# A fused attention and mixture-of-experts layer: routed experts computed on blocks of expert-sorted rows instead of densely, with three of four mixes and the routing moved into the attention

## What was changed

The routed experts are no longer computed for all rows. After routing, each row's position among the rows that chose the same expert is found with matmuls of 0/1 matrices (`count`), and each of the 2048 x 2 choices is scattered by an indirect DMA (128 rows each) into a DRAM array sorted by expert, in which every expert begins a new block of 128 rows. There are always 47 blocks (32 full ones and 15 for the rounding up), in 12 groups of 4. A group is loaded, transposed, split, multiplied with its experts' up weights (the expert is read from a register), squared, transposed, split, multiplied with the down weights, scaled by the row's weight while it is copied out of PSUM, and scattered to DRAM by one indirect DMA a block. At the end both arrays of 2048 result rows are loaded and added. The 4 shared quarters still run for every row, in one sweep before the groups.

The mixes of batches 0 to 2 run inside the attention, one every eight steps, and their routing on VectorE in its last three steps; batch 3's mix and routing run beside the shared quarters. The router's logits are plain float32 matmuls (16 columns) and the scores come from an exponential. The row maxima of a step are turned by one transpose in place of four. The exponentials' buffers and the order of the value products change with it. The products of the shared down weights have rows as stationary operand (256 columns, 48 matmuls a batch).

```diff
+def norm_rows(act, D, K, b):
+
+    act.wait_ge(K.scales_ready, b + 1)
+    act.wait_ge(K.heads_normed, D.TB * (b + 1))
+    for t in range(D.TB):
+        act.activation(rows_of(D, K, b)[:, t, 0:D.E], entry(K.x_sb, b * D.TB + t), ACT.Identity,
+                       bias=K.shift[:, t:t + 1], scale=K.rstd[:, t:t + 1]).then_inc(K.rows_normed, 1)
...
+def copy_plain(act, D, K, ps, b):
+
+    if b < D.B - 1:
+        act.wait_ge(K.rows_turned, b + 1)
+    else:
+        act.wait_ge(K.turned, b + 1)
+    for c in range(D.KC):
+        act.copy(plain_T(D, K, c), ps[c]).then_inc(K.plain_copied, 1)
...
+def exp_logits(act, D, K, ps, b):
+
+    act.wait_ge(K.logits_done, b + 1)
+    act.activation(K.score[:, b * D.TB:(b + 1) * D.TB, :].rearrange("p t e -> p (t e)"),
+                   ps[:, 0:D.TB * D.NE], ACT.Exp, scale=-1.0).then_inc(K.logits_exped, 1)
...
+def logits(pe, D, K, ps, b):
+
+    pe.wait_ge(K.plain_copied, D.KC * (b + 1))
+    for t in range(D.TB):
+        for c in range(D.KC):
+            ins = pe.matmul(ps[:, t * D.NE:(t + 1) * D.NE], plain_T(D, K, c)[:, t * P:(t + 1) * P], K.rw_T[:, c, :],
+                            start=c == 0, stop=c == D.KC - 1)
+    ins.then_inc(K.logits_done, 1)
...
+        def mix_at(stage):
+
+            return {G * b + G + 1 + stage: b for b in range(FIRST)}
+
+        HEADS, ROWS_AT, LOGITS = mix_at(2), mix_at(3), mix_at(4)
+        MEAN = mix_at(1)
+        SQUARE = mix_at(0)
+        ROUTE = STEPS - 3
...
-                for t in range(TB):
-                    ins = pe.transpose(M.ps_turn[0][0:2 * SH, t * P:(t + 1) * P],
-                                       M.neg_max2[:, i % 2, t].bitcast(F32).rearrange("p b h g -> p (b h g)"),
-                                       K.ident[:, :])
-                ins.then_inc(M.m_turned, 1)
+                pe.transpose(M.ps_turn[0][0:2 * SH * TB, 0:P],
+                             M.neg_max2[:, i % 2].bitcast(F32).rearrange("p b h g t -> p (b h g t)"),
+                             K.ident[:, :]).then_inc(M.m_turned, 1)
...
+            def fill_rows(j):
+
+                first, n = 3 * j, min(3, D.NB - 3 * j)
+                sp.dma_start(S.sorted[first * P:(first + n) * P, :].rearrange("(p r) e -> p r e", p=P),
+                             K.zeros_b[:, :].bitcast(F32).unsqueeze(1).to_broadcast([P, n, D.RW])).then_inc(K.filled, 16)
...
+                if i >= ROUTE:
+                    if i == ROUTE:
+                        dve.wait_ge(K.consts_set, D.CONSTS)
+                        dve.wait_ge(K.tables_set, 4)
+                        dve.wait_ge(K.router_loaded, 32)
+                        dve.wait_ge(K.logits_exped, FIRST)
+                    route(dve, D, K, R, steps, 0, FIRST * TB, i - ROUTE)
...
+            def load_sorted(g):
+                n = group_blocks(g)
+                if g >= 3:
+                    sp.wait_ge(routed[g % 3], 64 * (g // 3))
+                sp.dma_start(M.rows[:, g % 3, 0:n], S.sorted[4 * g * P:(4 * g + n) * P, :].rearrange(
+                    "(s p) e -> p s e", p=P)).then_inc(sorted_loaded[g % 3], 16)
...
+            sp.wait_ge(M.scattered, 16 * 2 * NT)
+            for g in range(NG):
+                load_sorted(g)
+            for j in range(3):
+                blocks = sum(group_blocks(g) for g in range(j, NG, 3))
+                sp.wait_ge(routed[j], 16 * blocks)
+            for b in range(B):
+                for k in range(2):
+                    first = k * B * T + b * T
+                    sp.dma_start(found_rows(b, k).rearrange("p (t e) -> p t e", e=E),
+                                 S.routed[first:first + T, :].rearrange("(t p) e -> p t e", p=P)
+                                 ).then_inc(found_loaded[2 * b + k], 16)
+            for b in range(B):
+                sp.wait_ge(M.combined, 2 * (b + 1))
+                sp.dma_start(S.out[b].rearrange("(t p) e -> p t e", p=P), entries(K.x_sb, b * TB, TB)
+                             ).then_inc(M.out_stored, 16)
+            sp.wait_ge(M.out_stored, 16 * B)
...
+            def scatter(k, first, n):
+                for b in range(first, first + n):
+                    for t in range(TB):
+                        at = b * TB + t
+                        pool.indirect_dma_start(
+                            out=S.sorted, out_offset=bass.IndirectOffsetOnAxis(ap=M.pos[:, k, at:at + 1], axis=0),
+                            in_=rows_of(D, K, b)[:, t], in_offset=None).then_inc(M.scattered, 16)
...
+            for g in range(NG):
+                for s in range(group_blocks(g)):
+                    if s == 0:
+                        pool.wait_ge(M.evicted_a, g + 1)
+                    if s == 2:
+                        pool.wait_ge(M.evicted_d, g + 1)
+                    pool.indirect_dma_start(
+                        out=S.routed, out_offset=bass.IndirectOffsetOnAxis(
+                            ap=M.rows[:, g % 3, s, E + 1:E + 2].bitcast(U32), axis=0),
+                        in_=y[g % 2][:, s], in_offset=None, bounds_check=2 * B * T - 1, oob_is_err=False
+                    ).then_inc(routed[g % 3], 16)
...
+            def rectify(g):
+                n = group_blocks(g) * P
+                act.wait_ge(M.hidden_done, g + 1)
+                act.activation(M.relu[:, g % 2, 0:n], M.ps_h[g % 2][:, 0:n], ACT.Relu).then_inc(M.rectified, 1)
+                act.wait_ge(M.rectified, g + 1)
+                if g >= 2:
+                    act.wait_ge(M.turned_mid, g - 1)
+                act.activation(M.act[:, g % 2, 0:n], M.relu[:, g % 2, 0:n], ACT.Square).then_inc(M.squared, 1)
...
+            def evict_a(g):
+                act.wait_ge(M.out_done, g + 1)
+                if g >= 2:
+                    act.wait_ge(routed[(g - 2) % 3], 64 * ((g - 2) // 3 + 1))
+                for s in range(2):
+                    ins = act.activation(y[g % 2][:, s], M.ps_o[0][:, s * E:(s + 1) * E], ACT.Copy,
+                                         scale=M.rows[:, g % 3, s, E:E + 1])
+                ins.then_inc(M.evicted_a, 1)
...
+            for b in range(B):
+                rows = entries(K.x_sb, b * TB, TB).rearrange("p t e -> p (t e)")
+                for k in range(2):
+                    dve.wait_ge(found_loaded[2 * b + k], 16)
+                    if k:
+                        dve.wait_ge(M.combined, 2 * b + 1)
+                    dve.tensor_tensor(rows, rows, found_rows(b, k), ALU.add).then_inc(M.combined, 1)
...
+            def down(b):
+                pe.wait_ge(M.low_done, NS * b + NS)
+                if b:
+                    pe.wait_ge(M.shared_added, 2 * b)
+                for t in range(TB):
+                    for n in range(NS):
+                        ins = matmul3(pe, M.ps_o[t // 2][:, (t % 2) * E:(t % 2 + 1) * E],
+                                      [M.act_hl[:, low, n, t * P:(t + 1) * P] for low in range(2)],
+                                      [w[:, n, E:2 * E] for w in (K.ffn_h, K.ffn_l)],
+                                      start=n == 0, stop=n == NS - 1)
+                ins.then_inc(M.down_done, 1)
...
+            def count(first, n, done):
+                ps = M.ps_x[1]
+                pe.matmul(ps[:, 0:(n + 1) * NE], K.ident_b[:, :], K.zeros_b[:, 0:(n + 1) * NE], start=True, stop=False)
+                pe.matmul(ps[:, 0:n * NE], K.above[:, :], K.chosen[:, first:first + n, :].rearrange("p t e -> p (t e)"),
+                          start=False, stop=False)
+                for t in range(first + n):
+                    at = max(0, t + 1 - first)
+                    ins = pe.matmul(ps[:, at * NE:(n + 1) * NE].rearrange("p (t e) -> p t e", e=NE), K.ones[:, :],
+                                    K.chosen[:, t, :].unsqueeze(1).to_broadcast([P, n + 1 - at, NE]),
+                                    start=False, stop=t == first + n - 1)
+                ins.then_inc(done, 1)
+
...
+            def turn_in(g):
+                pe.wait_ge(sorted_loaded[g % 3], 16 * (g // 3 + 1))
+                if g >= 1:
+                    pe.wait_ge(M.xg_low, KC * g)
                 for c in range(KC):
+                    for n in range(group_blocks(g)):
+                        ins = pe.transpose(M.ps_t[c][:, n * P:(n + 1) * P], M.rows[:, g % 3, n, c * P:(c + 1) * P],
+                                           K.ident[:, :])
+                ins.then_inc(M.turned_in, 1)
+
+            def owner(j):
+                return bass.ds(pe.snap((packs[j // D.PACK] // NE ** (j % D.PACK)) % NE), 1)
+
+            def weights_of(w, at, first, n):
+                return w[:, NS:NX, :][:, at, first:first + n].rearrange("p o i -> p (o i)")
+
+            def hidden(g, at):
+                pe.wait_ge(M.xg_low, KC * (g + 1))
+                if g >= 2:
+                    pe.wait_ge(M.rectified, g - 1)
+                for n in range(group_blocks(g)):
                     for c in range(KC):
+                        ins = matmul3(pe, M.ps_h[g % 2][:, n * P:(n + 1) * P],
```

(181 more changed lines are left out.)

1053 lines of the change are left out of this document (543 added, 510 removed).

## What the kernel has to compute

```python
x = x + attention(layernorm(x))       # 32 heads of 8 in pairs, causal softmax, difference of the two of a pair
h = layernorm(x)                      # 2048 rows x 256
# attention: aw = softmax(q k^T); (aw0 - lam * aw1) @ v; RMS norm of each head of 16; @ Wo
scores = sigmoid(h @ router_weight.T) # 2048 x 16 experts
# of 4 groups of experts the best 2 stay (sum of the group's top two of scores + e_bias),
# and of those the 2 best experts; their scores are normalised to sum 1
combine = zeros(2048, 16).at[rows, topk_indices].add(topk_weights)
h1 = einsum('th,ehi->tei', h, w_up)          # every expert: 256 -> 128
a = relu(h1) ** 2 * combine[:, :, None]      # zero for 14 of the 16 experts of a row
routed = einsum('tei,eih->th', a, w_down)    # 128 -> 256
shared = relu(h @ shared_up) ** 2 @ shared_down   # 256 -> 512 -> 256, for every row
x = x + routed + shared
```

## Where the time went without the edit

| what | value |
|---|---|
| time, median of 3 runs | 688.16 us (686.89 to 688.97) |
| the profiled execution's own time | 684.03 us |
| its span | 682.3 us |
| PE busy | 594.0 us (87%), 4058 matmuls |
| PEld busy | 382.1 us (56%) |
| DVE busy | 470.5 us (69%) |
| ACT busy | 349.2 us (51%) |
| POOL busy | 295.3 us (43%) |

### Its profile

One profiled execution on the slowest core, in us unless ns is written; L12 is line 12 of the kernel. 1 busy time (PEld: TensorE's weight loads), 2 busy tenths in 40 slices (PEclk: granted clock), 3 DMA queues, 4 the chain that ended last, 5 costly groups with the idle time before them and its releaser, 6 DMA issues. The chain is left out here.

```text
span 682.3 us, 11944 instructions
## 1 busy us (share of the span) xinstructions
PE 594.0 (87%) x4058; PEld 382.1 (56%) x4059; DVE 470.5 (69%) x765; ACT 349.2 (51%) x511; POOL 295.3 (43%) x468
## 2 busy tenths in 40 slices
PE   2995996799999999999986768979989799888996
PEld 1883442354454544455453546757766577766774
DVE  4663863488788888888642757695777687595764
ACT  3441253587787877777865323434334343433332
POOL 8000133476666766555636433342333343242442
PEclk9996576799999999999989979998989899899999
DMA  5378058333333332221040042104321062101420
GB/s 185 113 199 276 24 205 287 99 89 89 89 93 90 101 89 74 64 72 38 11 126 1 2 116 70 61 1 78 94 63 48 8 133 64 59 15 67 123 91 31
DMA packets 49622, 60.38 MB, mean 88 GB/s; under 512 B 5713, under 2 KB 28769, under 8 KB 49569
## 3 DMA queue, kind: packets, MB, share of 16 engines
q1 hardware_dynamic: 47904, 58.63, 29.4%
q10 hardware_dynamic: 1664, 1.07, 0.5%
HBM read 42.12 MB, written 17.04 MB: 87 GB/s over the span
## 5 line engine op out<-in xcount | busy, mean ns | idle before, releaser
L807 ACT ACTIVATE attend_probs<-ps_slot 128x1024 f32<-128x1024 f32 x160 | 162.6, 1023 | 51.7 <-PE ps_slot L927 51.6
L1175 POOL TENSOR_TENSOR experts_act<-experts_relu,experts_weight 128x512 f32<-128x512 f32 x64 | 85.5, 1336 | 148.6 <-ACT experts_relu L1241 128.1
L1115 DVE TENSOR_TENSOR experts_act_l<-experts_act,experts_act_h 128x512 fp32r<-128x512 f32 x76 | 85.3, 1123 | 71.1 <-ACT experts_act_h L1247 68.6
L1241 ACT ACTIVATE experts_relu<-experts_ps_h 128x512 f32<-128x512 f32 x80 | 47.8, 598 | 140.5 <-PE experts_ps_h L89 140.5
L734 POOL TENSOR_SCALAR_AFFINE_SELECT attend_probs<-attend_probs 128x512 f32<-128x512 f32 x128 | 80.0, 638 | 66.8 <-ACT attend_probs L807 63.1
L949 PE MATMUL ps_slot<-k_ring,q_ring 24*128 24x384 f32 (+3 forms) x512 | 87.9, 401 | 21.3 <-ACT attend_probs L807 13.4
L859 DVE TENSOR_REDUCE attend_neg_max<-ps_slot 128x2 f32<-128x1024 f32 x64 | 76.9, 1206 | 30.4 <-PE ps_slot L963 28.9
L990 PE MATMUL attend_ps_pv<-attend_probs,v_ring 128*17 128x512 f32 (+3 forms) x1024 | 91.1, 453 | 1.3 <-POOL attend_probs L734 1.3
L927 PEld LDWEIGHTS ps_slot<-q_ring,k_ring 26*128 26x128 f32 x512 | 41.8, 190 | 76.7 <-issue 62.5
L87 PE MATMUL experts_ps_o<-experts_act_l,ffn_h 128*128 128x512 f32 x160 | 70.3, 439 | 16.5 <-DVE experts_act_l L1115 16.0
L927 PE MATMUL ps_slot<-q_ring,k_ring 26*128 26x384 f32 (+3 forms) x512 | 82.7, 381 | 0.7 <-ACT attend_probs L807 0.7
(11 more groups left out here) (175 smaller groups left out, 943.7 us busy)
## 6 DMA issues: line engine op xcount, KB each, us to landing
experts_weight<-comb_rows SPq DMA_DIRECT2D x64, 256.0 KB, 3.2
q_ring<-q_halves SPq DMA_DIRECT2D x64, 96.0 KB
k_ring<-k_halves SPq DMA_DIRECT2D x64, 96.0 KB
q_halves<-ffn_h SPq DMA_DIRECT2D x8, 512.0 KB, 4.4
k_halves<-ffn_h SPq DMA_DIRECT2D x8, 512.0 KB, 4.7
values<-v_stage SPq DMA_DIRECT2D x4, 544.0 KB, 5.8
v_ring<-values SPq DMA_DIRECT2D x32, 68.0 KB, 1.9
q_halves<-ffn_l SPq DMA_DIRECT2D x8, 256.0 KB, 4.3
```

Source lines behind the costliest of these rows:

```text
L807: act.activation(M.probs[:, i % 2, n], slot("s", i, n)[:, :, :], ACT.Exp).then_inc(M.exp_done, 1)
L1115: eng.tensor_tensor(M.act_l[:, n % 2, :], M.act[:, n % 2, :], M.act_h[:, n % 2, :].bitcast(F32), ALU.subtract).then_inc(M.low_done, 1)
L1175: pool.tensor_tensor(M.act[:, n % 2, :], M.relu[:, n % 2, :], M.weight[:, e % 4, :], ALU.mult).then_inc(M.weighted, 1)
```

## Expected

TensorE was taken to bound both changed stages: the expert stage 214 us in place of 322 (108 saved), attention 10 longer, 688 - 108 + 10 = 590, plus 8 for hidden chains: 598 us, between 566 and 638.

## On the chip

New time over old: 1.0355, so slower.

The kernel became slower: 711.19 us (median of 4 runs, 708.16 to 716.48) against 687.52 us before (4 runs). The ratio is 1.0355, 95% interval 1.0314 to 1.0396. The profiled execution took 711.24 us, its span 709.5 us. TensorE's busy time fell from 594 to 518 us, and yet the end came later: its granted clock fell from a mean of 0.94 to 0.78, and it stood idle for long.

What follows compares the result with a forecast made beforehand.

Steps and rivals of the forecast that it cites:

- the price of the groups of sorted blocks: Expert stage: a group of four blocks costs 36 x 0.14 + 12 x 0.20 = 7.4 us of TensorE work.
- attention longer by: Attention: two more mixes add 24 us in all, the single transpose gives back 14 us, net 10 us longer.
- shared quarters, with the last batch's mix: Expert stage, shared sweep: 24 + 39 us of matmuls, 9 for batch 3's mix, with waits on VectorE 78 us.
- twelve groups of sorted blocks: Expert stage: twelve groups take 89 us, with filling, register reads and waits 102 us.
- tail, with the last scatter: End of the kernel: last scatter, 4 MB of loads in eight pieces, the adds and four stores, 34 us.
- the 8 us that it adds for hidden chains: Whole kernel: 8 us added to the sum of 590 us for what the new chains hide.
- the two added mixes: Attention, on full TensorE: about 9 us each, plus four table loads of 1.28 us a mix, 24 us in all.
- the 0.20 I read: TensorE: a 256-column matmul costs 0.20 us, read from distances between instructions.
- One transpose of the maxima in place of four: Attention: the single transpose gives back three quarters of 0.60 us in 32 steps, 14 us.
- the case against the indirect DMAs: Sweep and groups: indirect DMAs served singly at 4 us, groups 188 us, kernel near 734 us; slower given 0.03.

## Review

### Why the prediction was wrong

The forecast was 598 us, faster, with 566 to 638 us as range; the kernel took 711.19 us against 687.52 us before. The step that failed is the price of the groups of sorted blocks: the sum of TensorE's matmuls, with loads taken to run ahead of it, where three buffers made every group wait for the scatter of an earlier one. The terms of the sum, each beside what the trace shows:

| term | forecast | measured |
|---|---|---|
| attention longer by | 10 us | 57 us (last head 368.2 to 425.7 us) |
| shared quarters, with the last batch's mix | 78 us | 86 us (425.7 to 512) |
| twelve groups of sorted blocks | 102 us | 178 us (512 to 690) |
| tail, with the last scatter | 34 us | 20 us after the last scatter, which is in the row above |

The four differences are 117 us together, of the 121 us between the sum's 590 (without the 8 us that it adds for hidden chains) and the 711 measured.

**The main cause: a closed loop through DRAM in the groups, 83 us.** The forecast added up the matmuls of a group (7.4 us), checked that ScalarE and VectorE stay below it, and assumed that loads run ahead. They can't, and this alone made the kernel slower than the one before. The sorted rows have three buffers, and a buffer is free only when its group's results have been scattered. On PE, the transposes of group g+1 stand ahead of the down products of group g-1; their load waits for the scatter of group g-2. So every group pays the whole way in series: transposes 2.0 us, down products and their copy out of PSUM 4.2 us, 3.9 us from the first to the fourth indirect DMA on GpSimd (one every 1.29 us), 2.4 us until the last has landed, 3.7 us for the next load. That is the 16.1 us between one group's transposes and the next's, of which PE waits 8 us for the load; what matmuls it has then run partly at half clock (0.68 in the mean). With six buffers in place of three and nothing else changed the kernel took 628.16 us, a group 6.2 us and the twelve 91 us. Without the loop the forecast of 102 us would have been 11 too high, and the whole change a gain of 8%, still 30 us above the forecast, for the mixes.

Placing the down products ahead of the transposes on PE alone brought only 16 us (695.07 us), since ScalarE and VectorE have the same order: copy the next group's transposes, then evict the last group's products. A loop of waits has to be followed through the order of every engine that it passes.

**The second part: the two added mixes cost the attention twice what was forecast.** I priced each added one at 9 us of matmuls, and all the table loads and stalls at about 6 us in sum: 24 us for two. From the distance of the steps the first two cost 24 and 26 us, and the third 19, in place of some 6 us that the same five steps of the kernel before lost to its one mix. The own matmuls of a mix are about 7 us at the full clock, since a 256-column matmul costs 0.12 us and not the 0.20 I read: my row came from a stretch at half clock, and I didn't see it (the window 350 to 355 us of the kernel before has a granted clock of 0.66, and from 353.9 us on the same matmuls stand 0.12 us apart). In the first mix PE waits 8.9 us in seven places: five for a step of the mix on VectorE or ScalarE, which stands in their order behind the attention's own work, and two for an exponential behind table loads. The loop of scores, exponentials and maxima has only three PSUM slots to cover it. After these waits the granted clock falls from the full level to half (2.4 to 1.2 GHz) for six to twelve us at a time, and the mean is 0.78 from 180 to 250 us, where the kernel before held 1.00. The Trainium skill, "TensorE: Matmul & The Clock Gate", section "What's actually happening", says that the throttled state is the default and activity releases it; the trace agrees, with 0.50 in the windows behind these waits and 1.00 again later in the same mix. By difference, 24 less 7 less 8.9, some 8 us of the first mix are left for the half clock: an estimate.

What the runs say of its parts: without the heads' transposes, split and projection of the three batches the kernel took 683.70 us, 27 less, more than twice what their matmuls are worth; their turns in the three PSUM slots went with them. Without table loads it took 705.17 us, 6 less, hardly clear of the noise. The skill's "ScalarE: Activation LUTs", section "What ACT_TABLE_LOAD costs", gives 1283 ns for a load and 1380 ns for the drain with it. The trace agrees on the first with 1.28 us and not on the second: from the end of the activation ahead of a load to the start of the one behind it are 1.31 us. Twelve loads of 1.28 us would be 15 us of ScalarE, more than came back. With 78 matmuls of zeros added ahead of the waits, 16 us of work, it took 715.11 us, and the steps of the three mixes 1 to 3 us more, with the granted clock at 0.83 to 1.00 from 190 to 220 us where it had been 0.55 to 0.77. How the rest of a mix's price divides between waits and the half clock is not settled. That the clock makes a good part of it is argued from the windows, not shown.

**The one gain there.** One transpose of the maxima in place of four: I counted 14 us. An undisturbed step takes 7.7 to 7.8 us in place of 7.9 to 8.0, which would be some 5 us over 32 steps (an estimate), and the new order of the value products is in that too. So more than half of the 0.45 us a step that I counted was not on the path.

**What held.** The shared quarters (86 for 78 us), and the case against the indirect DMAs: the forecast's way to a slower kernel was that each would be served alone at 4 us. GpSimd issues one every 1.29 us, and the last lands 2.4 us after its issue starts. The skill's "DMA: Bandwidth & Descriptors", section "Anatomy of one DMA — SWDGE (gpsimd) path", fits 2.0 us plus the bytes at 436 GB/s for one DMA issued from GpSimd; for the 128 KB of a block that would be an estimate of 2.3 us, and the trace agrees with 2.4. They were not slow; they were in a loop. What follows the last scatter took 19.5 us, with the eight loads and four stores overlapped at 323 GB/s in the mean.

### What to carry to other kernels

Where a buffer is freed by a store and refilled by a load, write down the loop it closes (load, each engine's place in its order, store, landing) and divide its length by the number of turns that are truly open; where that period is longer than the busiest engine's sum, it sets the time, as the 16.1 us a group did here against 6.2. An item in an engine's order ahead of the wanted one is part of the loop too, on every engine that it passes. Buffers can be found in what is no longer read: three more, taken from the earlier phase's dead operand, were worth 83 us here. Before pricing an instruction by its distance in a row, read the granted clock of that window, and don't price a small chain that is threaded through a full loop by its own work: here it cost three times that.

### What the runs showed of the hardware

A matmul of split operands has a distance of 0.11 us to the next with 128 columns and 0.12 us with 256 at the full clock: the up products of a group at 547.16 and 547.27 us of the kernel after, and the down products at 529.26 and 529.38 us. At half clock both stand 0.21 us apart, as at 512.91 and 513.12 us (128 columns) and, after a wait of 8 us, at 544.42 and 544.63 us (256). So halving the columns brought next to nothing here, where the weights change at every matmul. And waits of PE of 1.7 and 1.3 us, 1.5 us of work apart, were followed by 12 us at half clock (192 to 204 us of the kernel after).

A switch of ScalarE's tables takes 1.31 us from one activation to the next, and an indirect DMA of 128 rows of 1 KB takes 0.98 us of GpSimd, with the next one's issue 1.29 us after its own.
